# A fused attention and expert kernel: VectorE's steps re-timed around the maxima and cut in halves, and the gate logits from eight more columns of the value product and the output projection

**Profile.** The page is one execution under the profiler, slowest core; times in us unless marked ns, Lnnn a source line. Parts: engine busy times, 40 slices in busy tenths (PEclk is TensorE's granted clock), DMA queues, the critical chain, the costliest instruction groups (busy, mean ns, idle before and its releaser), DMA issues.

```text
span 369.5 us, 7964 instructions
## 1 busy us (share of the span) xinstructions
PE 317.2 (86%) x2152; PEld 246.9 (67%) x2152; DVE 242.7 (66%) x925; ACT 164.2 (44%) x450; POOL 161.7 (44%) x192
## 2 busy tenths in 40 slices
PE   1787889979979888997999899859999999999920
PEld 1455546545644544754665799759999999999920
DVE  5774847975745584877445687658666666666566
ACT  2344344234453444431433666425566665555610
POOL 6201010737406210534527377776555555555571
PEclk9999999989999999997699999969999999999975
DMA  3990000100001000000034022233213222249038
GB/s 103 296 343 29 0 0 3 38 23 29 30 0 38 22 2 1 32 29 29 23 75 107 24 61 79 73 96 101 75 52 97 72 74 75 66 134 292 27 94 246
DMA packets 39035, 27.62 MB, mean 75 GB/s; under 512 B 4703, under 2 KB 35778, under 8 KB 38994
## 3 DMA queue, kind: packets, MB, share of 16 engines
q1 hardware_dynamic: 30450, 16.56, 17.0%
q0 software_dynamic: 4320, 8.47, 6.8%
q10 hardware_dynamic: 4224, 2.10, 1.9%
HBM read 15.95 MB, written 11.61 MB: 75 GB/s over the span
## 4 chain that ended last, share of the span: by engine, by line
PE 69%; DVE 11%; issue 7%; POOL 4%; ACT 3%; DMA 2%; DVEq 1%; SPq 0%; ACTq 0%; POOLq 0%
PE st L940 16%; PE pv L953 15%; PE pv L914 12%; PE wk L971 4%; PE st L1009 4%; PE wk L986 4%; PE st L1010 4%; PE wk L1025 2%; PE wk L1036 2%; POOL expert_results L484 2%; DMA spare<-expert_results 1%; PE wk L965 1%; POOL dispatched_rows L475 1%; DVE xn L671 1%; PE wk L994 1%
## 5 line engine op out<-in xcount | busy, mean ns | idle before, releaser
L576 ACT ACTIVATE hT<-st,b1T 128x128 f32<-128x128 f32 x284 | 81.1, 367 | 63.2 <-PE st L940 63.0
L475 POOL DMA_INDIRECT dispatched_rows<-rows,slot x64 | 63.2, 987 | 82.0 <-DVE slot L791 65.7
L484 POOL DMA_INDIRECT expert_results<-y_ring,xg x71 | 70.7, 995 | 54.7 <-DVE y_ring L636 47.7
L940 PE MATMUL st<-xgT,w_st 128*128 128x128 f32 x568 | 77.0, 279 | 3.8 <-DVE w_st L626 2.1
L953 PE MATMUL pv<-w_sb,hT 128*128 x568 | 75.7, 277 | 0.0
L540 ACT ACTIVATE prob<-st 128x512 f32<-128x512 f32 (+1 forms) x80 | 42.6, 532 | 74.2 <-PE st L1010 46.0
L914 PE MATMUL pv<-prob,V 128*65 128x512 f32 (+3 forms) x160 | 74.6, 549 | 0.0
L940 PEld LDWEIGHTS st<-xgT,w_st 128*128 128x128 f32 x568 | 70.4, 195 | 4.6 <-DVE w_st L626 2.7
L953 PEld LDWEIGHTS pv<-w_sb,hT 128*128 128x128 f32 x568 | 69.8, 194 | 0.0
L695 DVE TENSOR_REDUCE mpart<-wk 128x1 f32<-128x512 f32 (+2 forms) x80 | 45.8, 605 | 13.3 <-PE wk L989 7.4
L986 PE MATMUL wk<-k_hl,q_hi 128*128 128x512 f32 (+2 forms) x80 | 39.3, 529 | 3.9 <-DVE mpart L695 2.2
(11 more groups left out here) (176 smaller groups left out, 377.4 us busy)
## 6 DMA issues: line engine op xcount, KB each, us to landing
xg<-dispatched_rows SPq DMA_DIRECT2D x71, 65.0 KB, 2.2
w_sb<-in_L_ffn_w_dram SPq DMA_DIRECT2D x16, 256.0 KB, 6.1
xs_<-in_L_attn_x_dram SPq DMA_DIRECT2D x8, 256.0 KB, 5.4
out_dram<-xs_ ACTq DMA_DIRECT2D x8, 256.0 KB, 2.8
expert_results<-y_ring,xg POOLq DMA_INDIRECT x71
dispatched_rows<-rows,slot POOLq DMA_INDIRECT x64, 2.3
rows<-expert_results SPq DMA_DIRECT2D x4, 256.0 KB, 5.1
prob<-expert_results SPq DMA_DIRECT2D x4, 256.0 KB, 5.1
```

Of the source, the lines that this page charges most:

```text
L475: g.indirect_dma_start(out=disp, out_offset=bass.IndirectOffsetOnAxis(ap=slot[:, r, k, n:n + 1], axis=0), in_=rows[:, r, n, k, :], in_offs ...
L484: g.indirect_dma_start(out=ys, out_offset=bass.IndirectOffsetOnAxis(ap=goes_to[:, n % XG], axis=0), in_=y[:, n % UN, :], in_offset=None, b ...
L576: ins = a.activation(hT[:, k % HR, c * P:(c + 1) * P], h_ps[half][:, i * P:(i + 1) * P], ACT.Gelu, bias=b1T[:, bass.ds(e * FC + c, 1)])
L940: ins = t_.matmul(h_ps[half][:, i * P:(i + 1) * P], w1_st[:, k % WR, c * P:(c + 1) * P], xgT[:, k % XR], start=True, stop=True)
```

**Old kernel.**

| | before |
|---|---|
| time, median of 3 (lowest to highest) | 373.45 us (373.28 to 373.62) |
| the profiled execution: its own time, its span | 371.31 us, 369.5 us |
| PE (TensorE matmul) busy | 317.2 us, 86% |
| DVE (VectorE) busy | 242.7 us, 66% |
| ACT (ScalarE) busy | 164.2 us, 44% |
| POOL (GpSimd) busy | 161.7 us, 44% |
| chain that ended last: PE, DVE, issue, POOL | 69%, 11%, 7%, 4% |

**Reference program.**

```python
x = x + attention(layernorm(x)) @ w_out.T + b_out      # q, k, v from layernorm(x) @ w_qkv.T
h = layernorm(x)
logits = h @ gate_w                                    # 8 logits per token
top_w, top_idx = jax.lax.top_k(logits, 2)
top_w = softmax(top_w)                                 # depends on the gap of the two logits alone
x = x + sum over the two experts e of top_w * (gelu(h @ w1[e] + b1[e]) @ w2[e] + b2[e])
```

**Change tried.** The eight gate logits of a token are no longer computed from the normalized, transposed rows. At the start the gate matrix has its column means taken off (`average` matmul, one subtraction), and is put beside the value weights (`wgv`, 72 columns where there were 64) and, multiplied by the output projection with its bias, beside `wo_aug` (137 columns where there were 129). So the value product (VP) gives the residual's share of the logits and the projection (OP) gives attention's share; VectorE scales and adds the two into `logits`. The parts X2T (4 transposes and a ScalarE copy for each group) and the matmuls of LG are gone. The maxima are taken of logits that are not yet divided by the second layer norm's deviation; the gap of the two highest is scaled by it (`lead`, `gap`). LN1, NORM1, LN2 and NORM2 are cut in two parts each, LG in three, T2 in nine where there were four, and the planned times and lateness of the parts are other numbers. The gate's and the projection bias's loads, one more GpSimd fill and the two small matmuls come into the beginning.

```diff
-    PACE, XT_GAP, MX_GAP, LN1_LEAD, NORM1_GAP, MR_GAP, AS_GAP, OE_EARLY = 0.58, 0.0, 0.0, 8.09, 1.06, 1.0, 0.62, 0.5
-    BACK = (("OP", 0), ("OP", 1), ("LN2", 0), ("NORM2", 0), ("X2T", 0), ("LG", 0), ("RT", 0), ("RK", 0))
-    BACK_GAPS, SC_GAP, SC_PACE = (0.85, 0.88, 0.97, 1.0, 1.87, 1.56, 1.0, 1.95), 0.75, 1.42
-    LAST_GAPS, LAST_SC, LAST_LATE = (1.2, 1.0, 1.0, 1.6, 2.0, 2.0, 1.6, 0.5), 1.0, 1.0
-    TABLE_PARTS = 4
+    PACE, XT_GAP, MX_GAP, LN1_LEAD, NORM1_GAP, MR_GAP, AS_GAP, OE_EARLY = 0.56, 0.45, 0.2, 8.6, 1.9, 1.0, 0.62, 0.5
+    HALF = 0.5
+    BACK = (("OP", 0), ("OP", 1), ("LN2", 0), ("LN2", 1), ("LG", 0), ("LG", 1), ("LG", 2), ("NORM2", 0), ("NORM2", 1),
+            ("RK", 0), ("RT", 0))
+    BACK_GAPS, SC_GAP, SC_PACE = (0.85, 0.88, 0.8, 0.5, 0.5, 0.5, 0.5, 0.5, 0.5, 0.8, 1.0), 1.3, 1.42
+    LAST_GAPS, LAST_SC, LAST_LATE = (1.2, 1.0, 1.0, 1.0, 1.0, 1.0, 1.0, 1.0, 1.0, 1.0, 1.0), 1.0, 1.0
+    TABLE_PARTS = 9
...
-    ACT_LATE = {"XT": 0.2, "QP": 0.04, "KP": 0.21, "VP": 0.2, "MR": 0.04, "X2T": 0.2, "RT": 0.25}
-    DVE_LATE = {"QP": 0.2, "KP": 0.64, "MX": 0.35, "MR": 0.32, "OP": 0.32, "LG": 0.32, "RT": 0.27,
+    ACT_LATE = {"XT": 0.2, "QP": 0.04, "KP": 0.21, "VP": 0.2, "MR": 0.04, "RT": 0.25}
+    DVE_LATE = {"QP": 0.7, "KP": 0.85, "MX": 0.35, "MR": 0.36 - MR_GAP, "OP": 0.32, "LG": 0.32, "RT": 0.6,
...
-        timed += [(ln, 1, ("LN1", G, 0)), (norm, 1, ("NORM1", G, 0))]
+        timed += [(ln + HALF * n, 1, ("LN1", G, n)) for n in range(2)]
+        timed += [(norm + HALF * n, 1, ("NORM1", G, n)) for n in range(2)]
...
-    timed += [(end + 0.8 + n, 3, ("T2", NG - 1, n)) for n in range(TABLE_PARTS - 1)]
-    timed += [(end + 4.5, 3, ("TM", NG - 1, 0)), (end + 6.0, 3, ("T2", NG - 1, TABLE_PARTS - 1))]
+    timed += [(end + 0.8 + n + (1.5 if n >= TABLE_PARTS - 3 else 0), 3, ("T2", NG - 1, n)) for n in range(TABLE_PARTS)]
+    timed += [(end + 0.8 + TABLE_PARTS - 2.2, 3, ("TM", NG - 1, 0))]
...
+            g.memset(average[:, :], 1.0 / D).then_inc(consts0, 1)
...
-                elif stage == "X2T":
...
-                    a.activation(x2T[:, :], ps[:, :], copy).then_inc(bank_act, 1)
...
+            def normalize(into, G, part, means, roots, ready):
+                for t in (2 * part, 2 * part + 1):
+                    ins = v.tensor_scalar(into[t], xs_[:, G * GT + t], means[:, t, 0:1], roots[:, t:t + 1],
+                                          ALU.subtract, ALU.mult)
...
+                    if n == 0:
+                        v.tensor_tensor(std1[:, G], veps[:, :], rstd[:, :], ALU.mult).then_inc(std_ready, 1)
+                    normalize([xn[:, r, t] for t in range(GT)], G, n, mv, rstd, xn_ready)
...
+                        link(v.tensor_tensor(xl[:, :, :], V[:, values_of(G), 0:E],
+                                             std1[:, G].unsqueeze(2).to_broadcast((P, GT, E)), ALU.mult))
+                    for t in range(2):
+                        v.scalar_tensor_tensor(logits[:, 2 * n + t], both_tiles[:, t, D + 1:], rsum[:, t:t + 1],
+                                               xl[:, 2 * n + t], ALU.mult, ALU.add).then_inc(vec, 1)
...
+                        v.tensor_tensor(gap[:, :], lead[:, :], rstd2[:, :], ALU.mult).then_inc(gap_ready, 1)
...
+            t_.matmul(st[1][:, 0:E], average[:, :], gate[:, :], start=True, stop=True).then_inc(gate_mean, 1)
...
+                        t_.matmul(st[1][0:DH + 1, E:2 * E], wo_[:, :], wgv[:, 0:E], start=True,
+                                  stop=True).then_inc(gate_out, 1)
...
-                        ins = t_.matmul(ps[:, t * DH:(t + 1) * DH], xT[:, r, t * P:(t + 1) * P], wvT[:, :],
+                        ins = t_.matmul(ps[:, t * (E + DH):(t + 1) * (E + DH)], xT[:, r, t * P:(t + 1) * P], wgv[:, :],
...
-                        o = ps[:, t * (D + 1):(t + 1) * (D + 1)]
+                        o = ps[:, t * (D + 1 + E):(t + 1) * (D + 1 + E)]
...
-                elif stage == "X2T":
-                    pe.wait_ge(x2n_ready, G + 1)
-                    for t in range(GT):
-                        ins = t_.transpose(ps[:, t * P:(t + 1) * P], rows[:, r, t, 0, 0:D], ident[:, :])
-                    ins.then_inc(bank_full, 1)
-                elif stage == "LG":
-                    pe.wait_ge(gate_in, 16)
-                    pe.wait_ge(bank_act, ACT_READS[item("X2T", G) - 1])
-                    for t in range(GT):
-                        ins = t_.matmul(ps[:, t * E:(t + 1) * E], x2T[:, t * P:(t + 1) * P], gate[:, :],
-                                        start=True, stop=True)
-                    ins.then_inc(bank_full, 1)
```

More of the change, by code:

```diff
@@ L54, in preln_attention_moe @@
     SHARE = (1, 3, 5, 6)
-    N_FILLS, N_CONSTS, N_WEIGHTS = 22, 12, 5
+    N_FILLS, N_CONSTS, N_WEIGHTS = 23, 12, 5
     XR, HR, WR = 4, 4, 4
@@ L189, in preln_attention_moe @@
         wq_dup, wk_dup, wv_ = sb("wq_dup", [P, D]), sb("wk_dup", [P, D]), sb("wv_", [DH, D])
-        wo_ = sb("wo_", [P, DH])
-        wqT, wkT, wvT = sb("wqT", [D, P]), sb("wkT", [D, P]), sb("wvT", [D, DH])
-        wo_aug = sb("wo_aug", [DH + 1, D + 1])
+        wo_ = sb("wo_", [P, DH + 1])
+        wqT, wkT, wgv = sb("wqT", [D, P]), sb("wkT", [D, P]), sb("wgv", [D, E + DH])
+        wo_aug = sb("wo_aug", [DH + 1, D + 1 + E])
+        average = sb("average", [P, P])
         gate = sb("gate", [D, E])
@@ L202, in preln_attention_moe @@
         stats = sb("stats", [P, GT, 6])
+        stats2 = sb("stats2", [P, GT, 6])
         mv = sb("mv", [P, GT, 2])
@@ L215, in preln_attention_moe @@
         k_h1 = sb("k_h1", [DH + 1, KR * GQ], f32r)
-        V = sb("V", [P, VR * GT, DH + 1])
+        V = sb("V", [P, VR * GT, E + DH + 1])
+        std1 = sb("std1", [P, NG, GT])
+        xl = sb("xl", [P, GT, E])
+        logits = sb("logits", [P, GT, E])
+        lead = sb("lead", [P, GT])
         mpart = sb("mpart", [P, GT, GB])
@@ L459, in _ @@
                 r = G % 2
-                if stage == "LN1":
+                if stage == "LN1" and n == 1:
                     pool.wait_ge(var_ready, G + 1)
@@ L464, in _ @@
                     g.tensor_tensor(rstd[:, :], veps[:, :], mhalf[:, :], ALU.pow).then_inc(rstd_ready, 1)
-                elif stage == "LN2":
+                elif stage == "LN2" and n == 1:
                     pool.wait_ge(var2_ready, G + 1)
                     wait_count(pool, x2n_ready, G)
+                    wait_count(pool, gap_ready, G)
                     g.tensor_tensor(rstd2[:, :], veps2[:, :], mhalf[:, :], ALU.pow).then_inc(rstd2_ready, 1)
@@ L473, in _ @@
                         pool.wait_ge(copies_ready, G + 1)
+                        pool.wait_ge(tags_ready, G + 1)
                     for k in range(TOP):
@@ L527, in _ @@
                         act.wait_ge(pv_done, FIRST_STEP[GB])
-                    a.activation(V[:, values_of(G), 0:DH],
-                                 ps[:, 0:GT * DH].rearrange("p (t d) -> p t d", t=GT), copy).then_inc(bank_act, 1)
+                        act.wait_ge(x2_ready, 2 * (G - VR) + 1)
+                    a.activation(V[:, values_of(G), 0:E + DH],
+                                 ps[:, 0:GT * (E + DH)].rearrange("p (t d) -> p t d", t=GT), copy).then_inc(bank_act, 1)
+                    if G == 0:
+                        act.wait_ge(gate_out, 1)
+                        a.activation(wo_aug[:, D + 1:], st[1][0:DH + 1, E:2 * E], copy).then_inc(gate_set, 1)
                 elif stage == "MR":
@@ L598, in _, with layernorm_stats @@
             v.memset(k_h1[DH:DH + 1, :].bitcast(f32), 1.0).then_inc(consts0, 1)
-            def layernorm_stats(G, stats_of, mv_of, veps_of, ready):
-                for t in range(GT):
-                    ins = v.bn_stats(stats_of[:, t], xs_[:, G * GT + t])
+            def layernorm_stats(G, part, stats_of, mv_of, veps_of, ready):
+                for t in range(GT - 1) if part == 0 else (GT - 1,):
+                    v.bn_stats(stats_of[:, t], xs_[:, G * GT + t]).then_inc(vec, 1)
+                    links[0] += 1
+                if part == 1:
+                    dve.wait_ge(vec, links[0])
+                    for t in range(GT):
+                        v.bn_aggr(mv_of[:, t], stats_of[:, t]).then_inc(vec, 1)
+                    links[0] += GT
+                    dve.wait_ge(vec, links[0])
+                    v.tensor_scalar(veps_of[:, :], mv_of[:, :, 1], EPS, None, ALU.add).then_inc(ready, 1)
+            def normalize(into, G, part, means, roots, ready):
+                for t in (2 * part, 2 * part + 1):
+                    ins = v.tensor_scalar(into[t], xs_[:, G * GT + t], means[:, t, 0:1], roots[:, t:t + 1],
+                                          ALU.subtract, ALU.mult)
                     if t < GT - 1:
@@ L605, in layernorm_stats @@
                         links[0] += 1
-                link(ins)
-                for t in range(GT):
[L608 to L613, removed]
+                if part == 1:
+                    ins.then_inc(ready, 1)
             def take_rows(k):
```

(64 more changed lines are left out.)

35 lines of the change are left out of this document (18 added, 17 removed).

**Effect.** The edit saved 6.6% of the run time.

The changed kernel takes 348.36 us (median of 4, 347.23 to 351.81) against 373.45 us: the ratio is 0.934, with a 95% interval of 0.927 to 0.942. It is 25.1 us faster. The profiled execution took 347.23 us, with a span of 345.5 us; the spans differ by 24.0 us.

The account below looks back on a forecast made before the run. The prediction took TensorE to bound the kernel where the change acts. It summed 373.5 - 10.9 - 3 + 2 - 4 + 0.5 = 358 us, between 350 and 368.

Parts of the forecast that it names:

- I take 3 us off the 12.6 us of waits: Attention: shorter pieces between VectorE's maxima cut TensorE's 12.6 us of waits for the last maximum by 3 us.
- TensorE's removed work, 10.9 us net,: Attention: dropping transposes (4.8 us) and logit matmuls (7.8 us), less 1.7 us of widening, takes nearly 10.9 us off.
- The widening: Attention: wider projection and value product add 1.7 us in all if their time grows with the columns.
- VectorE's extra work, plus 2 us,: Group's back part: about 48 more small VectorE instructions, 8 us over the whole attention, put 2 us back.
- The strongest way to the other side: Attention: VectorE sets the pace, last-maximum waits double (+12.6 us), table pieces delay expert weights; near 375 us; slower: 0.09.
- The second table, minus 4 us,: Second table: earlier values through the shorter back part and a later matmul save 4 us, including part of the slow time.
- The beginning, plus 0.5 us: Kernel start: one fill and a few loads before the first matmul lose 0.5 us.

**Why the prediction was right or wrong.**

It forecast 358 us (350 to 368) and faster; the kernel took 348.36 us. The direction held, the size did not: 25.1 us instead of 15.5. The miss of the range is smaller than the errors of the terms, since they partly cancel: one was far too small, two too large.

**The main cause of the gain is the place of one small step in the engines' lists: VectorE's small reduction `mneg`, which turns a group's maxima into a row, and TensorE's step that takes it moved up.** In most groups they moved ahead of the next group's query product, in the others ahead of other work of VectorE. In the kernel before with the four planning numbers for this alone changed, the time fell from 373.35 to 361.59 us; in the changed kernel with the old numbers alone, it rose from 348.36 to 361.65 us. TensorE's wait before the row of maxima went from 12.6 to 1.4 us in the first and from 4.1 to 10.5 us in the second. At like granted clocks the second difference is 9.4 us (358.80 us at 0.957, 349.45 at 0.959).

**The step that failed** was "I take 3 us off the 12.6 us of waits". The prediction read the wait as one for VectorE's last maximum, because the row names VectorE's reduction `mneg` as releaser, and expected shorter pieces between the maxima to help a little. The maxima were done long before, 1.6 to 5.9 us ahead of the reduction's start in the eight groups. In five of the eight groups the query product of the next group stood ahead and was moved behind: in one of them VectorE idled 3.22 us in front of that group's query subtraction, a round trip over TensorE and ScalarE, with the reduction ready behind it. These five waits fell from 7.2 to 0.5 us. In the two groups with the longest waits (2.37 and 2.11 us) the reduction stood behind a normalization, and behind 3.1 us of ranking and table work; with the first group's wait these fell from 5.4 to 0.9 us. The diff had what was needed: a lateness for the row of maxima that became negative, one for the query product that grew by 0.5 and a gap of 0.45 ahead of the query product. The prediction did not ask which instruction would stand in front of which. The term was some 9 to 13 us instead of 3.

**TensorE's removed work, 10.9 us net,** was oversized. With the transposes and gate products put back and nothing waiting for them, the kernel took 355.85 us, 7.5 us more. The 12.6 us of busy time are 9.9 us from start to start, and part of that fills waits. The widening was put at up to 1.7 us and is small: the projection's products went from 11.0 to 10.4 us of busy time, the value products from 8.0 to 8.1.

**VectorE's extra work, plus 2 us,** did not show. Its busy time rose by 4.0 us, not the 8 estimated, and most of its waits shrank: the wait for the gate product, 9.4 us in the kernel before, is gone, those for the copies of new keys and queries fell from 24.2 to 5.6 us, while those for GpSimd's root ahead of the first normalization rose from 4.3 to 9.0 us. The strongest way to the other side that the prediction named, VectorE setting the pace, did not come about: the wait before the row of maxima fell instead of doubling, and TensorE's waits for VectorE's copies of the expert tiles' weights fell from 2.1 to 0.2 us.

**The second table, minus 4 us,** was right in mechanism. With its old planned times alone the kernel took 351.16 us, 2.8 us more, and the wait for its values was 3.15 us instead of 0.63, followed by eight products in 2.06 us. The prediction gave part of this to the shorter back part; the run shows that the later place of the matmul does it.

**The beginning, plus 0.5 us:** the first matmul starts at 7.27 us instead of 6.94, released by the load of the projection's bias. The first row of maxima comes 2.0 us later (24.43 against 22.44), yet the second comes 1.1 us earlier (29.88 against 31.00).

**What the sum left out is the clock.** Summed over stretches of 4 us up to the last expert product, length times (1 - granted clock) is 10.3 us in the kernel before and 3.4 us in the changed one, a difference of 6.9 us of the 24.0 between the profiled spans. Much of it is the tail of the waits: with the four planning numbers alone changed in the kernel before, the sum over attention fell from 6.8 to 1.7 us. Kernel before, around the row of maxima of group 7, for which TensorE waited 2.11 us until 171.38:

```profile
168.00:172.00 4.00, 1.89 (x13) 1.03 (x11) 2.79 (x15) 0.28 (x1) 2.26 (x3) 0.91 0.08 25
172.00:176.00 4.00, 4.00 (x14) 2.99 (x14) 2.03 (x7) 1.18 (x2) 1.57 (x2) 0.50 0.13 42
176.00:180.00 4.00, 4.00 (x13) 2.99 (x13) 3.29 (x19) 1.48 (x3) 1.25 (x2) 0.50 0.00 0
180.00:184.00 4.00, 4.00 (x14) 1.99 (x13) 0.91 (x3) 1.71 (x4) 3.09 (x4) 0.81 0.11 37
```

The clock stood at 0.50, its lower level of 1.2 GHz, for 8 us and more behind the wait. The changed kernel, around the same row, for which it waited 1.63 us until 161.64:

```profile
160.00:164.00 4.00, 2.17 (x27) 1.59 (x27) 2.69 (x14) 0.77 (x2) 1.94 (x2) 0.88 0.15 50
164.00:168.00 4.00, 4.00 (x13) 2.48 (x12) 0.92 (x6) 2.46 (x6) 1.29 (x2) 0.70 0.36 83
168.00:172.00 4.00, 4.00 (x19) 2.40 (x17) 2.23 (x11) 1.89 (x4) 3.08 (x4) 1.00 0.70 166
```

It was full again from 168 us on. The Trainium skill, "TensorE: Matmul & The Clock Gate", section "What's actually happening", says that the array has these two clocks and that idleness brings the lower one; the trace agrees, with a granted clock of 0.50 behind a wait.

Not all of the clock follows the waits. With the four numbers alone changed, the kernel before also ran at 0.50 from 20 to 32 us, with no wait over 1.3 us since its first product. And the sum misses the start, where the rows say 1.00 while products run at half speed: the key product of a group takes 1.92 us at 14.42 in the changed kernel and 1.02 us at 21.64. With VectorE's halves joined it still took 1.92 us at 23.53.

What remains: turned alone, the three parts are worth 12 to 13, 7.5 and 2.8 us by the medians, 23 us of the 25. Put back together they gave 365.35 to 376.72 us, so their overlap, and the share of VectorE's halves (joined again, 352.73 us, the interval overlapping that of the changed kernel), are not settled. The other planning numbers of the change were not turned alone. With all three put back and these (and the halves) left in, one execution took 373.52 us at a clock of 0.950, where the kernel before took 372.89 us at 0.950: no gain is shown for what was left in.

**What to carry to other kernels.**

When a wait names an engine as releaser, look at what that engine did between the moment when the releasing instruction's inputs were ready and its start. If it idled for another engine, or did work that nobody waits for, the order in its list is at fault and not its load, and a few numbers can be worth more than the removed work. Put the small step that another engine waits for ahead of any step that needs a round trip over others, and move it in both lists together: in this kernel shared banks are handed on in list order, so lists that disagree could wait for each other (no run here tried it). Cost removed matmuls from start to start, and add to each long wait of TensorE the work that may run at half clock behind it.

**What the runs showed of the hardware.**

- Not every wait lowers the clock. Behind waits of 2.11, 2.37 and 3.95 us in the kernel before it fell to 0.50; behind waits of 1.62 us (at 51.34) and 1.74 us (at 145.16) it stayed full, while behind 1.63 us in the changed kernel it fell. In the kernel before with the four planning numbers alone changed it fell behind a wait of 1.95 us for new keys (to 0.56 in 108 to 110 us).
- TensorE's first products run at half speed, and how long differs: the key product took 1.92 us (1.02 at full speed) at 14.42 us in the changed kernel, and at 23.53 us with VectorE's halves joined. The granted clock reads 1.00 in both stretches.
- Executions of one kernel on one core differed by up to 3%: 347.23 to 351.81 us for the changed kernel, 365.35 us at a clock of 0.975 to 376.72 us at 0.949 with the three parts put back. The kernel with only TensorE's work put back kept within 0.3 us (355.69 to 355.99) at a clock of 0.968 each time.
- Eight more columns of a product with 64 or 129 are nearly free: from start to start at full clock, four value products take 0.81 us with 64 as with 72 columns, two projections 0.36 us with 129 and 0.38 us with 137.
